# A fused attention-and-feed-forward kernel: six phases instead of eight, 512-column up products, gate row as two rows

**Profiler page.** One profiled execution on the slowest core, in us unless ns is written; L12 is line 12 of the kernel. 1 busy time (PEld: TensorE's weight loads), 2 busy tenths in 40 slices (PEclk: granted clock), 3 DMA queues, 4 the chain that ended last, 5 costly groups with the idle time before them and its releaser, 6 DMA issues.

```text
span 153.4 us, 2903 instructions; the slowest of 8 cores (147.9 to 153.4 us)
## 1 busy us (share of the span) xinstructions
PE 134.6 (88%) x1003; PEld 125.0 (81%) x1003; DVE 108.9 (71%) x349; ACT 98.1 (64%) x209; POOL 99.5 (65%) x102
## 2 busy tenths in 40 slices
PE   0697099889699999999999999999999999999960
PEld 0475079578388989999998999999999999999950
DVE  2998853689789899999968299924905731978563
ACT  3276227966164789696689558668947769865900
POOL 2552291853930758997999999788337657497341
PEclk9999969999959999999999999999999999999998
DMA  4929996000089805200000000000000000001112
GB/s 39 287 89 254 285 308 237 0 0 2 0 220 273 316 15 201 77 4 0 0 0 4 0 0 0 4 0 0 2 4 2 0 0 4 0 0 73 68 68 68
DMA packets 3856, 11.15 MB, mean 73 GB/s; under 512 B 641, under 2 KB 1410, under 8 KB 3074
## 3 DMA queue, kind: packets, MB, share of 16 engines
q1 hardware_dynamic: 3698, 10.83, 23.1%
q10 hardware_dynamic: 144, 0.13, 0.3%
HBM read 9.91 MB, written 1.05 MB: 71 GB/s over the span
## 4 chain that ended last, share of the span: by engine, by line
PE 75%; DMA 7%; POOL 5%; DVE 4%; SPq 3%; ACT 3%; issue 2%; DVEq 0%; ACTq 0%; POOLq 0%
PE ps_hid L553 10%; PE ps_hid L554 10%; PE ps_hid L555 10%; PE ps_acc L553 9%; PE ps_acc L554 9%; PE ps_acc L555 9%; PE ps_gate L636 5%; DMA wgate_raw<-wgate 5%; PE ps_T L585 3%; DMA gate_row_sb<-gate_row 2%; SPq L372 2%; PE ps_out L655 2%; POOL wup_lo L492 2%; ACT rows_g L807 1%; PE ps_hid L693 1%
## 5 line engine op out<-in xcount | busy, mean ns | idle before, releaser
L526 POOL TENSOR_TENSOR hid_lo<-past,hid_hi 128x512 fp32r<-128x512 f32 x30 | 40.3, 1350 | 22.1 <-ACT hid_hi L807 22.1
L988 ACT ACTIVATE past<-ps_hid,cols_sb 128x256 f32<-128x256 f32 x62 | 25.9, 469 | 17.7 <-PE ps_hid L555 11.8
L807 ACT ACTIVATE hid_hi<-past 128x512 fp32r<-128x512 f32 x31 | 19.6, 632 | 1.0
L553 PE MATMUL ps_hid<-x1T_hi,wup_hi 128*128 128x256 f32 x64 | 18.6, 290 | 0.0
L553 PE MATMUL ps_acc<-wdown_hi,hid_hi 128*128 128x256 f32 x64 | 18.5, 290 | 0.0
L554 PE MATMUL ps_hid<-x1T_lo,wup_hi 128*128 128x256 f32 x64 | 18.0, 282 | 0.0
L555 PE MATMUL ps_hid<-x1T_hi,wup_lo 128*128 128x256 f32 x64 | 18.0, 281 | 0.0
L554 PE MATMUL ps_acc<-wdown_lo,hid_hi 128*128 128x256 f32 x64 | 18.0, 281 | 0.0
L555 PE MATMUL ps_acc<-wdown_hi,hid_lo 128*128 128x256 f32 x64 | 17.9, 280 | 0.0
L553 PE MATMUL ps_hid<-yT_hi,fup_hi 128*128 128x256 f32 x62 | 17.6, 284 | 0.0
L554 PE MATMUL ps_hid<-yT_lo,fup_hi 128*128 128x256 f32 x62 | 17.5, 283 | 0.0
(11 more groups left out here) (245 smaller groups left out, 395.5 us busy)
## 6 DMA issues: line engine op xcount, KB each, us to landing
scales<-s SPq DMA_DIRECT2D x2, 1024.0 KB, 7.5
x_in<-x_own SPq DMA_DIRECT2D x4, 256.0 KB, 4.8
past<-x_past SPq DMA_DIRECT2D x2, 512.0 KB, 5.0
wdown_raw<-w SPq DMA_DIRECT2D x1, 1024.0 KB, 10.3
wup_raw<-w SPq DMA_DIRECT2D x1, 1024.0 KB, 12.2
wup_raw<-q SPq DMA_DIRECT2D x1, 1024.0 KB, 7.1
wdown_raw<-q SPq DMA_DIRECT2D x1, 1024.0 KB, 12.1
out<-rows_g SPq DMA_DIRECT2D x3, 256.0 KB, 2.4
```

Of the source, the lines that this page charges most:

```text
L526: nc.gpsimd.tensor_tensor(low, plain, high.bitcast(F32), ALU.subtract).then_inc(low_done, 1)
L553: nc.tensor.matmul(dst, w_hi, a_hi, start=start, stop=False, **kw)
L807: return nc.scalar.activation(dst, src, ACT.Identity, scale=scale, bias=bias)
L988: last = nc.scalar.activation(plain[:, h, :], hidden(q, h), ACT.Silu, bias=bias[:, m:m + 1])
```

**Starting point.**

| what | value |
|---|---|
| time, median of 3 runs | 155.64 us (155.06 to 155.98) |
| profiled execution, slowest of 8 cores | span 153.4 us (cores: 147.9 to 153.4) |
| time on record for that execution by itself | none; the three times above stand beside it |
| TensorE matmul busy | 134.6 us (88%) |
| VectorE, ScalarE, GpSimd busy | 108.9, 98.1, 99.5 us |
| chain that ended last, share of TensorE | 75% |

**Reference program.**

```python
def attn(x):                              # x: one normalised sequence, T x 256
    xn   = layernorm(x) * n1_g + n1_b
    beta = xn @ in_proj.T                 # 64 complex eigenstates
    c    = causal_conv(beta, decay**n * exp(1j * n * frequency))
    eig  = concat(coupling(c.real), coupling(c.imag))
    x    = x + sigmoid(xn @ gate_w.T + gate_b) * (eig @ out_proj.T)
    x2   = layernorm(x) * n2_g + n2_b
    return x + silu(x2 @ mlp_w1.T + mlp_b1) @ mlp_w2.T + mlp_b2      # 256 -> 1024 -> 256

def ffn(x):
    h = layernorm(x) * gamma + beta
    return x + 0.5 * (silu(h @ dequant(fc1) + b1) @ dequant(fc2) + b2)  # 256 -> 1024 -> 256

x = x + layernorm(attn(layernorm(x)))
x = x + layernorm(ffn(layernorm(x)))
```

**Patch.** Phases: `mlp` of groups 2 and 3 becomes one phase, and so does `ffn` of groups 0 and 1. In these two a slot takes one tile of 128 features for both groups, with matmuls of 512 columns in `up` and one activation of 512 columns; `down` stays as it was. The transposed inputs lie as [tile, group, column] for it, and the accumulators get other banks. The gate bias comes from the host in two rows of a 64-row tile (rows 0 and 32, the rest zero), is rounded by ScalarE, its rest taken by VectorE, and enters one product over 64 rows; no step on GpSimd and no transfer inside the chip. Idle products are steps of their own, `warm`, one product in each, five in all. All five lists have another order.

```diff
-            return ps_gate[:, t, :] if p == len(PHASES) - 1 and t else ps_acc[:, p % 2, t, :]
+        def acc_bank(kind, g):
+            if kind == "mlp":
+                return [ps_acc[:, 0, :, :], ps_acc[:, 1, :, :], ps_gate[:, :, :], ps_out[:, :, :]][g]
+            return [ps_acc[:, 0, :, :], ps_acc[:, 1, :, :], ps_beta_bank[:, :, :]][g]
...
-        PHASES = [("mlp", 0), ("mlp", 1), ("mlp", 2), ("ffn", 0), ("mlp", 3), ("ffn", 1), ("ffn", 2), ("ffn", 3)]
+        PHASES = [("mlp", (0,)), ("mlp", (1,)), ("mlp", (2, 3)), ("ffn", (0, 1)), ("ffn", (2,)), ("ffn", (3,))]
...
+        SLOT = [(kind, groups, s) for kind, groups in PHASES for s in range(SLOTS * len(groups))]
...
         LOADS = in_order("""
-            cols:0 const:0 gate_row:0 x:0 x:1 win:0 past:0 gain_rows:0 gate_rows:0 past:1 x:2 wout:0 win_rows:0
-            wgate:0 x:3 w2:0 w1:0 coup:0 later_rows:0""")
+            cols:0 x:0 past:0 win:0 x:1 gate_rows:0 wout:0 gain_rows:0 const:0 win_rows:0 past:1 wgate:0 x:2
+            coup:0 x:3 w1:0 later_rows:0 w2:0""")
         TENSOR = in_order("""
-            turn_x:0 beta_bias:0 turn_spiral:0 beta:0 turn_spiral:1 gate_product:0 turn_spiral:2 turn_x:1
-            turn_spiral:3 spiral_total:0 past_sum:0 past_sum:1 beta:1 past_sum:2 past_sum:3 state_of_offset:0
-            couple:0 state:0 turn_x:2 out:0 beta:2 gate_product:1 out:1 turn_x1:0 gate_product:2 turn_x:3 up:0
-            up:1 beta:3 up:2 gate_product:3 out:2 turn_x1:1 up:3 down:0 down:1 up:4 down:2 up:5 up:6 turn_x1:2
...
+            warm:0 beta_bias:0 warm:1 warm:2 turn_x:0 warm:3 beta:0 turn_spiral:0 turn_spiral:1
+            turn_spiral:2 turn_spiral:3 spiral_total:0 past_sum:0 past_sum:1 turn_x:1 state_of_offset:0
+            past_sum:2 past_sum:3 gate_product:0 state:0 couple:0 beta:1 turn_x:2 warm:4 out:0
+            gate_product:1 beta:2 turn_x:3 gate_product:2 out:1 beta:3 turn_x1:0 gate_product:3 up:0 up:1
+            turn_x1:1 out:2 up:2 down:0 down:1 up:3 up:4 up:5 out:3 down:2 turn_x1:2 up:6 down:3 up:7
+            turn_x1:3 down:4 down:5 down:6 up:8 up:9 up:10 down:7 up:11 down:8 up:12 down:9 up:13 turn_y:0
...
         POOL = in_order("""
-            split_gate_row:0 x_factor:0 x_inner:0 x_factor:1 weight_rows:0 past_factor:0 x_factor:2 x_inner:1
-            past_factor:1 x_factor:3 low_wdown:0 low_wdown:1 low_wup:0 low_wup:1 low_wdown:2 low_wup:2 low_wup:3
-            first_factor:0 first_factor:1 low_wdown:3 x_inner:2 low_hidden:0 x1_factor:1 low_hidden:1
...
+            x_factor:0 x_factor:1 past_factor:0 weight_rows:0 past_factor:1 x_factor:2 x_inner:0 x_inner:1
+            x_factor:3 low_wup:0 x_inner:2 x_inner:3 low_wup:1 first_factor:0 low_wup:2 low_wup:3
+            first_factor:1 low_wdown:0 low_wdown:1 x1_factor:1 low_hidden:0 low_hidden:1 low_wdown:2
...
-        IDLE = {("turn_x", 0): 27, ("beta", 0): 4, ("gate_product", 0): 2, ("out", 1): 3, ("gate_product", 1):
-                3, ("turn_x", 2): 9, ("beta", 2): 3}
+        WARM = 1
...
-            def gate_rows(_):
-                sp.wait_ge(gate_row_split, 4)
-                for part in range(3):
-                    load(gate_three[part:part + 1, :], gate_parts[:, part, :], gate_three_in)
...
+            def warm(_):
+                for _ in range(WARM):
+                    nc.tensor.matmul(ps_acc[:, 0, 0, :], idle_rows[:, 0:P], idle_rows[:, :], start=True, stop=True)
...
             def gate_product(g):
...
-                pe.wait_ge(gate_three_in, 48)
+                pe.wait_ge(gate_rows_lod, 1)
+                pe.wait_ge(ones_made, 1)
                 for t in range(ST):
-                    last = nc.tensor.matmul(ps_gate[:, t, :], ones_three[:, :], gate_three[:, :], start=False, stop=True,
+                    last = nc.tensor.matmul(ps_gate[:, t, :], ones_pair[:, :], gate_pair[:, :], start=False, stop=True,
                                             skip_group_check=True)
...
             def up(q):
...
-                for h in range(2):
-                    m = 2 * s + h
+                for h, m in enumerate(features(q)):
+                    if len(groups) == 1:
+                        dst, tokens = hidden(q, h), slice(groups[0] % 2, groups[0] % 2 + 1)
+                    else:
+                        dst, tokens = ps_hid[:, q % 2, :, :], slice(0, 2)
                     for c in range(KT):
...
-                        last = three(hidden(q, h), w_hi[:, c, m * P:(m + 1) * P],
-                                     w_lo[:, c, m * P:(m + 1) * P], a_hi[:, b, c, :], a_lo[:, b, c, :],
+                        high = a_hi[:, c, tokens, :].rearrange("p b n -> p (b n)")
+                        low = a_lo[:, c, tokens, :].rearrange("p b n -> p (b n)")
+                        last = three(dst, w_hi[:, c, m * P:(m + 1) * P], w_lo[:, c, m * P:(m + 1) * P], high, low,
                                      start=(c == 0), stop=(c == KT - 1))
...
+            def high_gate_rows(_):
+                act.wait_ge(gate_rows_in, 16)
+                scaled(gate_pair[:, :], gate_rows_sb[:, :]).then_inc(gate_rows_hid, 1)
...
+            def low_gate_rows(_):
+                dve.wait_ge(gate_rows_hid, 1)
+                nc.vector.tensor_tensor(gate_pair[32:64, :], gate_rows_sb[32:64, :],
+                                        gate_pair[32:64, :].bitcast(F32), ALU.subtract).then_inc(gate_rows_lod, 1)
```

More of the change, by code:

```diff
@@ L25 @@
 LATER_ROWS = ("mlp_b2", "fc2_b")
+GATE_ROWS = 64
 def build(nc, D, K2, M, TOKENS):
@@ L141, in build @@
         xT = sb("xT", [P, 2, KT, W])
-        x1T_hi, x1T_lo = (sb(f"x1T_{h}", [P, 2, KT, W], F32R) for h in ("hi", "lo"))
-        yT_hi, yT_lo = (sb(f"yT_{h}", [P, 2, KT, W], F32R) for h in ("hi", "lo"))
+        x1T_hi, x1T_lo = (sb(f"x1T_{h}", [P, KT, 2, W], F32R) for h in ("hi", "lo"))
+        yT_hi, yT_lo = (sb(f"yT_{h}", [P, KT, 2, W], F32R) for h in ("hi", "lo"))
         turned_in = sb("turned_in", [P, NG, W])
@@ L231, in build @@
         past_loaded = [sem(f"past_loaded{h}") for h in range(2)]
-        cols_in, gain_rows_in, later_rows_in, gate_row_in, const_in, win_in, wgate_in = (
-            sem(n) for n in ("cols_in", "gain_rows_in", "later_rows_in", "gate_row_in", "const_in", "win_in", "wgate_in"))
+        cols_in, gain_rows_in, later_rows_in, gate_rows_in, const_in, win_in, wgate_in = (
+            sem(n) for n in ("cols_in", "gain_rows_in", "later_rows_in", "gate_rows_in", "const_in", "win_in", "wgate_in"))
         win_rows_in, wout_in, coup_in, w1_in, w2_in = (
@@ L242, in build @@
         tanh_made, offset_made, rows_centred = sem("tanh_made"), sem("offset_made"), sem("rows_centred")
-        plain_made, gate_row_split, slot_read = sem("plain_made"), sem("gate_row_split"), sem("slot_read")
-        gate_three_in, past_summed, past_squared = sem("gate_three_in"), sem("past_summed"), sem("past_squared")
-        gate_rest_made, first_normed = sem("gate_rest_made"), sem("first_normed")
+        plain_made, gate_rows_hid, gate_rows_lod, slot_read = (
+            sem(n) for n in ("plain_made", "gate_rows_hid", "gate_rows_lod", "slot_read"))
+        past_summed, past_squared = sem("past_summed"), sem("past_squared")
+        ones_made, first_normed = sem("ones_made"), sem("first_normed")
         first_var, first_factored, first_shifted, first_made, first_hid, first_lod = (
@@ L272, in build, with features @@
             [sem(f"{n}{t}") for t in range(ST)] for n in ("last_acc", "last_var", "last_factor", "last_out"))
-        PHASES = [("mlp", 0), ("mlp", 1), ("mlp", 2), ("ffn", 0), ("mlp", 3), ("ffn", 1), ("ffn", 2), ("ffn", 3)]
-        Q = SLOTS * len(PHASES)
-        phase_of = {what: p for p, what in enumerate(PHASES)}
+        PHASES = [("mlp", (0,)), ("mlp", (1,)), ("mlp", (2, 3)), ("ffn", (0, 1)), ("ffn", (2,)), ("ffn", (3,))]
+        LAST = ("ffn", NG - 1)
+        SLOT = [(kind, groups, s) for kind, groups in PHASES for s in range(SLOTS * len(groups))]
+        Q = len(SLOT)
+        end_of = {(kind, g): q + 1 for q, (kind, groups, _) in enumerate(SLOT) for g in groups}
+        def features(q):
+            _, groups, s = SLOT[q]
+            return (2 * s, 2 * s + 1) if len(groups) == 1 else (s,)
         def in_order(text):
@@ new lines, in build @@
+            down:28""")
+        SCALAR = in_order("""
+            decay_tanh:0 sine:0 half_angle_sine:0 square_sine:0 past_sums:0 high_gate_rows:0 past_squares:0
+            move_x:0 scale_spiral:0 scale_spiral:1 norm_x:1 scale_spiral:2 scale_spiral:3 move_x:1
+            centre_rows:0 high_wup:0 norm_x:2 gate_tanh:0 copy_wout:0 norm_x:3 high_wdown:0 high_wup:1
+            move_x:2 gate_tanh:1 move_x:3 gate_tanh:2 first_norm:0 first_norm:1 plain_x1:0 high_x1:0
+            norm_x1:1 activate:0 activate:1 plain_x1:1 high_x1:1 gate_tanh:3 high_wdown:1 activate:2
+            activate:3 activate:4 norm_x1:2 plain_x1:2 activate:5 high_x1:2 norm_x1:3 activate:6 plain_x1:3
```

(134 more changed lines are left out.)

112 lines of the change are left out of this document (41 added, 71 removed).

**After the run.** Change in run time: +1.3%.

The changed kernel took 156.95 and 157.87 us, the kernel before 155.71 us (median of 4 runs); the ratio is 1.0126, with a 95% interval of 1.0079 to 1.0174.

The account below looks back on a forecast made before the run. Time was taken as set by when the up products can start and the TensorE work left then, the opening being held by a transfer: 155.6 - 6 - 3 - 1 = 145.6, plus 1 us of new waits: 146.6 us, range 141 to 152.5.

Parts of the forecast that it names:

- 1 us for new waits where groups 2 and 3 are now needed together: In the joint phase of groups 2 and 3: new waits were to add 1 us to the forecast time.
- First up product 6 us earlier, at 42 us: In the opening: 4.4 us of wait, up to 1.8 of slow clock, about 1.5 of idle products saved; VectorE keeps part.
- The mechanism: In the opening: split taken out of the load queue, gate product behind the past sums, giving back TensorE's 4.4 us wait.
- the 2.9 us of beta and gate of group 3: Last beta and gate products (0.9 and 2.05 us) now precede the first up product; 3 us saved behind it.
- VectorE, put at some 28 us of work by 40 us: In the opening: VectorE, busy some 28 us by 40 us, was to keep back part of the saving.
- 512 columns save 1 us: 96 wide products replace 192; a pair guessed to cost 5% less than twice 0.12 us, saving 1 us.
- The way named for a slower outcome: Opening: with five idle products instead of 51 the clock stays low, first up product near 55 us, 158 us; chance slower 0.10.

**Why the prediction was wrong.**

It forecast 146.6 us (141 to 152.5), 5.8% faster; the kernel became 1.3% slower.

The main cause: between its first up product and its last matmul TensorE waits 3.9 to 6.7 us on each core, where the kernel before waited 0.3 to 0.5 us. Its new list reaches the out products (those with `out_proj`) of groups 2 and 3 before VectorE has rotated those groups back, and it waits there, up to 4.6 us at a time. For group 3 TensorE asks 16.9 us earlier than before (at 58.8 instead of 75.7 us, 13.5 us of it by the order of the list and 3.4 us by the earlier start), and VectorE delivers 11.0 us earlier. Behind that wait the granted clock is low on seven of the eight cores, until 68.2 us on the slowest, which costs some 2.1 us more there. With the joint phase of groups 2 and 3 kept and three lists reordered (GpSimd's long steps moved away from VectorE's rotation of group 3, TensorE's out product and VectorE's low part moved) the ratio to the kernel before fell from 1.0126 to 1.0016 (0.9965 to 1.0067).

Point by point:

- **"1 us for new waits where groups 2 and 3 are now needed together": this step failed.** On the slowest core it was 6.3 us more of waits and about 2.1 us of slow clock behind them. The prediction took over from the kernel before that TensorE runs without a gap once the up products have started. That was true of the old lists, in which the rotated-back scan of group 3 was done 1.4 us before TensorE came to it, and not of the new ones, in which TensorE comes 4.4 us too early. Busy shares do not show this: VectorE was busy 14.4 of the 15 us from 45 to 60 us and GpSimd 23.3 of the 24 us from 77 to 101 us, but in the kernel before, with hardly a wait, 13.6 and 22.8 us.
- **The joint phase as the reason was wrong too.** With the phase split in two and the steps of group 3 moved back, the ratio was 1.011 (1.005 to 1.0171), no better than the change, while with the phase kept and the lists reordered the loss was gone. That the waits return elsewhere was seen four times: with the out product later in TensorE's list, 1.9 and 1.8 us came back at the next steps; with GpSimd's offsets moved, 2.0 us at a low part; with the phase split, 3.2 us at the normalised y; with that mended, 1.6 us for GpSimd.
- **A part of the VectorE chain was hidden in single rows.** Its two-input operations of 256 columns took 1.4 us instead of 0.42 us while GpSimd ran; with GpSimd's long steps moved away, two of these rows fell back to 0.42 us and the wait of TensorE behind them shrank by 1.9 us. VectorE's scan of group 3 took 1.89 us on four cores and 0.75 us on four with the same lists; that sets whether the wait is 4.6 or 3.4 to 3.5 us. The Trainium skill, "SBUF — State Buffer", section "Who interferes with whom", has a VectorE instruction with two SBUF inputs contend with a GpSimd instruction that reads SBUF; the trace agrees, at 1.37 us with and 0.42 us without.
- **"First up product 6 us earlier, at 42 us": mis-sized.** It came at 44.06 instead of 47.46 us, 3.4 us earlier. The mechanism held: no wait for the gate weights is left, the gate product follows the past sums, and the 2.9 us of beta and gate of group 3 come ahead of the up products as forecast. Two things were missed. The identity matrix went from the second to the ninth load and landed at 12.15 us, so that the first turn began at 12.2 instead of 10.25 us. And the first products ran at half speed: the first beta product took 2.04 us, the second 1.03 us, with 3 idle products ahead of the first turn instead of 27. With 30 there, on the two cores where they took effect, the way from the first beta product to the first up product took 27.0 us instead of 28.3 to 31.4 us, and the ratio was 1.0048 (0.9997 to 1.01). The 3.4 us compare slowest core with slowest core; over the eight cores it was 1.5 us (43.6 instead of 45.1 us). VectorE, put at some 28 us of work by 40 us, was busy 29.1 us.
- **"512 columns save 1 us": about 0.7 us**, 0.233 us a start instead of twice 0.12 us, 96 times.
- **The way named for a slower outcome**, a slow clock through the whole opening with 158 us, came near the time for another reason: the opening was slow only until about 20 us, some 2 us in all by the two cores above, and still ended earlier than before.

What stays open: the shares of the reorderings were not all measured one by one, and neither a split phase nor the faster opening was tried with the last, best orders. Nor is it shown that any order of these lists keeps TensorE free of waits after the earlier start; 1.7 us of wait for GpSimd remained on every core in the best one.

**What to carry to other kernels.**

An engine that runs without gaps after a certain point does so by the grace of what the others have made by then. Before counting an earlier start as a gain, compare for every hand-over when the new list asks for it with when the old trace shows it made, and take each engine's order as part of the change. Where two engines' lists are moved against each other, look for VectorE rows that grew while GpSimd was busy: here they were 2.5 to 3.3 times their usual length.

**What the runs showed of the hardware.**

The opening's TensorE rows were at half speed while the granted clock read 1.00: in the changed kernel the beta product of the first group took 2.04 us on all eight cores and that of the second 1.03 us, after TensorE had waited 7.1 us for its first weights (slowest core). So the durations of like products, not the granted clock alone, tell the level in the first stretch. Twenty idle products at the start and nine just ahead of the first turn brought full speed on two of eight cores, and not on six; the granted clock of 10 to 20 us then read 0.86 and 0.88 on the two, 0.54 to 0.60 on five of the others and 1.00 on the sixth. In the kernel before, with 27 idle products ahead of its first turn and 4 ahead of that beta product, it took 1.03 to 1.10 us on seven of eight cores.

The granted clock of 0.58 from 60 to 68.2 us followed a wait of 4.58 us; matmuls of 256 columns then started 0.21 us apart instead of 0.12 us, over 60 to 70 us the granted clock was 0.66 to 0.83 on the four cores with a wait of 4.6 us, and with a wait of 3.4 to 3.5 us it was 1.00 on one core and 0.66 to 0.83 on three others.

A VectorE scan of 256 columns and a GpSimd subtraction of 512 columns, the scan 0.04 to 0.07 us ahead in the trace, did not always end the same way: in the changed kernel 1.89 us for the scan and 1.29 us for the subtraction on four cores, 0.75 and 1.78 us on three (on the eighth core the scan had 0.8 us of lead).
